# First sparse FFN of a two-layer block: gate and up products whole in fp32, rings of six buffers

## What was changed

The gate and up products of the first FFN read the fp32 rows and fp32 weights directly: one product per half of the contraction in place of three. The copies that split the rows and the gate-up weights into a rounded value and a remainder go. ScalarE copies the turned rows once, into a ring of three. The down product stays as it was. Rings of rows and results go from four to six places, and the store issued after load b is that of block b-10. VectorE copies every result, where ScalarE took every other one. The sixteen scatters of the last pair but one move from the start of first_experts to the end of the attention phase.

```diff
-    RING, LAG = 4, 6
+    RING, LAG, TURNED = 6, 10, 3
...
-    gu = sb("gu_high", [P, E0, KT, GU0], F32R), w["gu_low"]
...
-    hT = [half[:].rearrange("p k (b t) -> p b k t", b=2) for half in routing.hT]
+    xT = sb("xT", [P, TURNED, KT, P])
...
         def store(b):
-            sp.wait_ge(y_ready[b % 2], b // 2 + 1)
+            sp.wait_ge(y_ready, b + 1)
...
         for k in range(routing.T):
-            routing.scatter(pool, LAST - 1, 1 - B, k, rows_by_expert)
-        for k in range(routing.T):
             routing.scatter(pool, LAST, B, k, rows_by_expert)
...
         def gate_up(b, e):
-            pe.wait_ge(hT_ready, b + 1)
-            if b < E0:
-                pe.wait_ge(gu_split, b // EACH + 1)
+            pe.wait_ge(xT_ready, b + 1)
             if b >= 2:
                 pe.wait_ge(gated_ready, b - 1)
-            products = [(k, a, c) for k in range(KT) for a, c in HALVES]
-            for k, a, c in products:
-                last = nc.tensor.matmul(gu_banks[b % 2][:, 0:GU0], hT[a][:, b % 2, k, :], gu[c][:, bass.ds(e, 1), k, :],
-                                        start=((k, a, c) == products[0]), stop=((k, a, c) == products[-1]))
+            for k in range(KT):
+                last = nc.tensor.matmul(gu_banks[b % 2][:, 0:GU0], xT[:, b % TURNED, k, :], w["gu"][:, bass.ds(e, 1), k, :],
+                                        start=(k == 0), stop=(k == KT - 1))
             last.then_inc(gu_ready, 1)
...
         def copy_x(b):
             act.wait_ge(tr_ready, b + 1)
-            nc.scalar.copy(hT[0][:, b % 2], tr_banks[b % 2][:, 0:C].rearrange("p (k t) -> p k t", k=KT)).then_inc(high_ready, 1)
+            if b >= TURNED:
+                act.wait_ge(gu_ready, b - TURNED + 1)
+            nc.scalar.copy(xT[:, b % TURNED], tr_banks[b % 2][:, 0:C].rearrange("p (k t) -> p k t", k=KT)).then_inc(xT_ready, 1)
...
-            if i >= 2 and i % 2:
-                copy_y(i - 2)
...
-        def low_x(b):
-            dve.wait_ge(high_ready, b + 1)
-            nc.vector.tensor_tensor(hT[1][:, b % 2], tr_banks[b % 2][:, 0:C].rearrange("p (k t) -> p k t", k=KT), hT[0][:, b % 2],
-                                    ALU.subtract).then_inc(hT_ready, 1)
...
-        low_gu(0)
         routing.low(dve, LAST, banks[0])
...
-            if i + 2 < BLOCKS0:
-                low_x(i + 2)
             if 1 <= i <= BLOCKS0:
                 low_h(i - 1)
-            if i >= 2 and i % 2 == 0:
+            if i >= 2:
                 copy_y(i - 2)
...
             step(STEPS - 1, 1, None, adds=False, look=False)
+            for k in range(routing.T):
+                routing.scatter(pool, STEPS - 2, 0, k, rows_by_expert)
```

More of the change, by code:

```diff
@@ L376, in first_experts @@
     table_ready = sem("table_ready")
-    gu_high_ready = sem("gu_high_ready")
-    gu_split = sem("gu_split")
     down_high_ready = sem("down_high_ready")
@@ L383, in first_experts @@
     weight_ready = sem("weight_ready")
-    high_ready = sem("high_ready")
-    hT_ready = sem("hT_ready")
+    xT_ready = sem("xT_ready")
     gu_ready = sem("gu_ready")
@@ L392, in first_experts @@
     down_ready = sem("down_ready")
-    y_ready = [sem("y_ready_0"), sem("y_ready_1")]
+    y_ready = sem("y_ready")
     y_stored = [sem(f"y_stored_{r}") for r in range(RING)]
@@ L450, in transpose_x @@
             if b >= 2:
-                pe.wait_ge(hT_ready, b - 1)
+                pe.wait_ge(xT_ready, b - 1)
             for k in range(KT):
@@ L478, in project_down @@
             if b >= 2:
-                pe.wait_ge(y_ready[b % 2], b // 2)
+                pe.wait_ge(y_ready, b - 1)
             for i, (a, c) in enumerate(HALVES):
@@ L494, in _ @@
         pe.wait_ge(table_ready, 1)
+        pe.wait_ge(weights_loaded, 16 * 2)
         transpose_x(0)
@@ L525, in copy_h @@
             nc.scalar.copy(h[0][0:I0, b % 2], h_banks[b % 2][0:I0, 0:P]).then_inc(high_h_ready, 1)
[L527 to L535, removed]
         def high_down(piece):
@@ L539, in high_down @@
             nc.scalar.copy(down[0][0:I0, at], w["down"][0:I0, at]).then_inc(down_high_ready, 1)
-        act.wait_ge(weights_loaded, 16 * 2)
-        high_gu(0)
         routing.high(act, LAST, banks[0])
@@ L547, in _ @@
         for piece in range(1, PIECES):
-            high_gu(piece)
             high_down(piece)
@@ L584, in copy_y @@
                 dve.wait_ge(y_stored[b % RING], 16 * (b // RING))
-            nc.vector.tensor_copy(y[:, b % RING], y_banks[b % 2][:, 0:C]).then_inc(y_ready[b % 2], 1)
+            nc.vector.tensor_copy(y[:, b % RING], y_banks[b % 2][:, 0:C]).then_inc(y_ready, 1)
         chain = Chain(dve, look, 0)
         chain.start(0)
[L590 to L593, removed]
         def low_down(piece):
@@ L683, in _ @@
         for piece in range(1, PIECES):
-            low_gu(piece)
             low_down(piece)
-        low_x(0)
-        low_x(1)
         for i in range(BLOCKS0 + 2):
@@ L2697, in program @@
             wf["router_low"] = early.enter_context(nc.sbuf_tensor("router0_low", tables["router0"], F32R))
-            for name, shape in {"gu": [P, E0, KT, GU0], "down": [P, E0, C]}.items():
-                wf[name], wf[f"{name}_low"] = place_twice(early, f"{name}0", shape)
+            wf["gu"] = early.enter_context(nc.sbuf_tensor("gu0", [P, E0, KT, GU0], F32))
+            wf["down"], wf["down_low"] = place_twice(early, "down0", [P, E0, C])
             xout0 = early.enter_context(nc.sbuf_tensor("x_first", [P, 2, 2, C], F32))
```

## What the kernel has to compute

```python
logits = x @ gate_weight.T                     # x: layer-normed tokens [4096, 256]
probs = softmax(logits)
top_vals, top_idx = top_k(probs, 8)
# keep the leading ones whose cumulated share is under 0.8 (at least one), renormalise
combine = sum(one_hot(top_idx, 32) * rw[..., None], axis=1)

def body(acc, params):
    w_gu, w_d, ce = params                     # [192, 256], [256, 96], weight of the expert
    gu = x @ w_gu.T
    g, u = split(gu, 2, axis=-1)               # 96 each
    h = silu(g) * u
    return acc + h @ w_d.T * ce[:, None]
```

## The kernel as it stood

| quantity | value |
|---|---|
| median of three runs | 2742.94 us |
| profiled execution, its own time | 2746.32 us |
| its span in the trace | 2744.5 us |
| TensorE matmul busy | 2137.2 us (78%) |
| VectorE busy | 1828.7 us (67%) |
| ScalarE busy | 1216.2 us (44%) |
| GpSimd busy | 1069.7 us (39%) |
| DMA, mean over the span | 123 GB/s |

### Profiler output for the unedited kernel

How to read it: one execution, slowest core, us unless ns; L and a number is a source line. 1 busy time by engine, 2 the same in 40 slices (tenths; PEclk the granted TensorE clock), 3 DMA queues, 4 the chain that set the end, 5 groups by cost and what they waited for, 6 DMA issues and landing times. The chain is left out here.

```text
span 2744.5 us, 58262 instructions
## 1 busy us (share of the span) xinstructions
PE 2137.2 (78%) x15684; PEld 1880.7 (69%) x15684; DVE 1828.7 (67%) x5151; ACT 1216.2 (44%) x3865; POOL 1069.7 (39%) x1237
## 2 busy tenths in 40 slices
PE   5577777428778888844888888888888888749988
PEld 4456555327677777634887878787878888649977
DVE  5576767555665555525777777777778777576656
ACT  3111111224334444424666666566656666644422
POOL 3256666550100000026654545454545451140044
PEclk8677777659789999976999999999999999969999
DMA  9876666244334444453322222222222220243354
GB/s 321 311 266 246 232 237 234 84 161 142 105 115 146 146 143 144 141 184 50 53 52 49 51 48 53 49 52 46 52 49 51 52 47 17 90 139 115 124 175 146
DMA packets 222509, 337.31 MB, mean 123 GB/s; under 512 B 27707, under 2 KB 156347, under 8 KB 221115
## 3 DMA queue, kind: packets, MB, share of 16 engines
q1 hardware_dynamic: 168691, 241.20, 26.5%
q0 software_dynamic: 53504, 92.32, 14.2%
HBM read 139.68 MB, written 193.74 MB: 121 GB/s over the span
## 5 line engine op out<-in xcount | busy, mean ns | idle before, releaser
L1869 ACT ACTIVATE ga_probs<-bank,ga_bias 128x128 f32<-128x128 f32 (+1 forms) x512 | 215.6, 435 | 247.7 <-DVE ga_bias L2008 247.5
L320 POOL DMA_INDIRECT first_rows_by_expert<-rf_rows,rf_idx x256 | 264.9, 1035 | 79.9 <-issue 79.9
L444 POOL COPY fe_weight<-fe_xb 128x1 f32 x288 | 57.2, 199 | 544.9 <-DMA fe_xb<-first_rows_by_expert 487.1
L464 PE MATMUL bank<-gu_low,rf_hT_high 128*128 x576 | 184.3, 320 | 90.0 <-DVE fe_gated L574 48.6
L1638 POOL DMA_INDIRECT ga_even_sum<-first_results_by_expert,ga_places_now x128 | 223.5, 1746 | 63.0 <-issue 37.2
L574 DVE SCALAR_TENSOR_TENSOR fe_gated<-fe_silu,fe_weight,bank 128x96 f32<-128x96 f32 x288 | 90.3, 313 | 235.2 <-ACT fe_silu L519 234.1
L1731 PE MATMUL bank<-ga_kr,ga_q 128*128 128x128 f32 (+1 forms) x1024 | 214.2, 333 | 18.3 <-issue 13.2
L464 PEld LDWEIGHTS bank<-gu_low,rf_hT_high 128*128 128x128 f32 x576 | 115.4, 200 | 143.2 <-issue 143.1
L1638 POOL DMA_INDIRECT ga_odd_sum<-first_results_by_expert,ga_places_now x128 | 193.9, 1515 | 39.0 <-issue 38.4
L1877 ACT ACTIVATE ga_probs<-ga_probs,ga_rinv 128x128 f32<-128x128 f32 (+1 forms) x512 | 208.1, 468 | 0.0
L519 ACT ACTIVATE fe_silu<-bank 128x96 f32<-128x96 f32 x288 | 72.3, 251 | 306.4 <-PE bank L464 306.4
(11 more groups left out here) (379 smaller groups left out, 7660.3 us busy)
## 6 DMA issues: line engine op xcount, KB each, us to landing
rows_by_expert<-zeros SPq DMA_DIRECT2D x8, 9472.0 KB, 35.2
fe_xb<-first_rows_by_expert SPq DMA_DIRECT2D x288, 144.0 KB, 2.1
first_results_by_expert<-fe_y SPq DMA_DIRECT2D x288, 128.0 KB, 2.0
ex_xb<-rows_by_expert SPq DMA_DIRECT2D x80, 128.0 KB, 2.0
results_by_expert<-ex_y SPq DMA_DIRECT2D x80, 128.0 KB, 1.7
gu<-in_gu SPq DMA_DIRECT2D x1, 6144.0 KB, 20.8
gu<-in_gu SPq DMA_DIRECT2D x4, 1408.0 KB, 10.4
first_rows_by_expert<-zeros SPq DMA_DIRECT2D x33, 144.0 KB, 1.8
```

Of the source, the lines that this page charges most:

```text
L320: self.nc.gpsimd.indirect_dma_start(out=by_expert[:, :], out_offset=bass.IndirectOffsetOnAxis(ap=self.idx[:, b, k, s:s + 1], axis=0), in_= ...
L464: last = nc.tensor.matmul(gu_banks[b % 2][:, 0:GU0], hT[a][:, b % 2, k, :], gu[c][:, bass.ds(e, 1), k, :], start=((k, a, c) == products[0] ...
L1869: last = nc.scalar.activation(probs[:, r, c], s[:, c], ACT.Exp, bias=bias[:, r, tile:tile + 1], accum_out=rsum[:, r, tile:tile + 1])
```

## Forecast, written ahead of the run

The prediction took TensorE to set the pace in the first FFN, at 1.97 us a block. From 2743 us it took 101 for the loop and added 8 for the start: 2650 us, range 2610 to 2710.

## Measured

New time over old: 0.974, so faster.

The kernel after takes 2672.84 us (median of four runs, 2669.35 to 2677.54) against 2744.39 us of before, measured beside it (four runs). The ratio is 0.974, with a 95% interval of 0.972 to 0.976: about 72 us less.

What follows compares the result with a forecast made beforehand.

Steps and rivals of the forecast that it cites:

- The hole is the read, not data: First FFN: about 0.57 us a block ahead of the first gate-up product is issue, where TensorE reads the expert number.
- The products cost the same, the hole shrinks: First FFN block: six rounded products 0.69 us, two whole 0.64; 12 to 8 instructions let the sequencer hide most of the hole.
- 101 us from the loop: First FFN loop: a block falls from 1.97 to about 1.62 us; 0.35 saved, times 288, is 101 us.
- The next limit is SyncE: First FFN: after TensorE the DMA issuer limits; load about 0.95 us, store about 0.4 more, near 1.4 to 1.5 a block.
- The wider rings save nothing alone: First FFN: more places for rows and results save nothing by themselves, since the products hardly wait for loads.
- A later start, 8 us net: Start of first FFN: moved scatters delay the handover, 11 us lost; dropping the first weight split gives back about 3.

## Review

### Why the prediction was right, and which of its steps failed

The change takes 72 us off: 2744.39 to 2672.84 us, ratio 0.974 (0.972 to 0.976). The forecast was 2650 us, faster, within 2610 to 2710. The direction, the stage and the cost at the start were right. The saving in the loop was put at 101 us and measured 82, and the statement that the wider rings save nothing was wrong. That the sum came out near owes something to luck: it took a pace that the rings make possible and gave the rings no part.

**The main cause.** Two limits lay close together on each block of the first FFN, and the change lowered both. One is TensorE's own order of work: twelve products and a hole of 0.54 us a block in which its sequencer reads the expert's number and works out addresses. The other is the chain that feeds it: a result is copied, its store issued, then the next load, then the rows land. Lowering the first alone (the change with four places and the store six blocks behind, as before) left 26 of the 72 us; lowering the second alone (six places and the store ten behind, twelve products) gave 16 us; both together give 72. In us of the loop, from one profile each: 35, 14 and 82. The 30 us of the time beyond the sum (33 of the loop) come only when both limits move.

**The hole is the read, not data: right.** The forecast took the hole ahead of each block's gate-up products for the read of the expert's number. With the expert's number a constant of the program, and nothing else changed, the hole vanished and the old kernel took 56 us less. With VectorE's subtraction left out, so that TensorE waited for ScalarE's copy alone, it stayed (0.58 us) and the ratio was 0.997; with six places as well, 0.996 against 0.993 with the places alone. So removing the split won next to nothing. The read's own record is 0.30 us long, and from its start to the first gate-up weight load pass 0.87 us; the rest is register work, a range check and the address, all of which the constant took away with the read. The Trainium skill, Perfetto Trace Analysis, Sequencer Loop, says that instructions for the engine are pushed into a queue, while control instructions are executed by the sequencer itself. By that, a queue runs dry during such a read unless enough work lies in it; the trace agrees, since the hole stands just where the read does and goes with it.

**The products cost the same, the hole shrinks: right, with a size off.** The gate-up part takes 0.75 us with six rounded products and 0.75 us with two whole ones, from the first product to the turn behind it. The forecast had 0.69, which it took from the weight loads (the products are 0.75), and 0.64. The records of the whole products start 0.16 us apart, so 0.33 a product as forecast, but the first one takes 0.10 more. The forecast let the sequencer run ahead and hide most of the hole. It did run ahead: the read itself got no shorter, but starts 0.39 us ahead of the last down product's weight load in place of 0.18. The hole went from 0.54 to 0.29 us, about half and not most of it. Whether the longer products or the fewer instructions bring the read forward was not separated.

**101 us from the loop: too large, 82 measured.** The forecast took 0.35 us off each of 288 blocks, from one block of 1.97 us to 1.62. The first 49 blocks did give 0.345 us each. The last 205 gave 0.28 (1.98 to 1.70), and the 33 in which VectorE also finds result places gave 0.21 (2.88 to 2.66); that stretch had been treated like the others.

**The next limit is SyncE: right, but it is nearer than forecast.** The forecast put the issue of a load and a store at 1.4 to 1.5 us a block. The queue shows 1.61: 0.39 from the load to the store and 1.22 from the store to the next load, 0.79 of it to read the row's number and form the address. That last figure comes from the kernel after with the first rows of the blocks as constants, where a load followed its store after 0.43 us. That kernel took 2657.93 us, 15 to 19 less than the change, at 1.635 us in the last 205 blocks. SyncE's 1.61 us and TensorE's own 1.62 (the median with constant rows) lie level, so each long store or late landing costs time: with the reads 31 of the later blocks took over 1.8 us, without them none. This is most of what the term missed: 205 x 0.065 = 13 us of the 19.

**"The wider rings save nothing alone": wrong, and the largest error.** With four places and the store six behind, the changed kernel took 2722.25 us, a ratio of 0.991 (0.989 to 0.992) to the old kernel where the full change has 0.974. The reason given was that the products hardly waited for loads, 2.6 us in 300. That was true at the old pace only. With the store six behind, the load of block b+7 is issued 1.56 us after result b starts to be copied and lands 2.3 us later, 3.9 us in all, though its place had been free for 3.9 us or more. Three blocks of 1.97 us cover that, three of 1.60 only just, and each late landing then costs time. Even at the old pace rings alone were worth 16 us. The forecast's 1.62 us a block is a pace that only the wider rings and the later store allow (1.88 without them).

**A later start, 8 us net: right in sum.** The forecast had 11 us of later handover, less 3 for the dropped weight split. The first silu came at 608.7 us, not 601.1, 7.6 us later. The sixteen scatters moved ahead of the handover, so that GpSimd's first work of the new phase went from 535.8 to 545.3 us, and the 37.2 us of padding writes behind it, already as long as the scatters, began at 563.4 in place of 555.6. The move was not run by itself, nor was the dropped split, and other profiles of the kernel after with one thing altered have the first silu at 610.5 and 614.3.

**The rest.** 7.6 - 81.8 - 2.9 = -77.1 us is the difference of the two profiled spans; the last term lies in the later phases, which the change does not touch, and this stretch took 1542 to 1550 us in the eight profiles. VectorE's copying of every result was not run by itself either.

### What to carry to other kernels

An engine that waits little for its loads shows only that the load chain is as quick as the engine is now. Before forecasting a faster engine, add up the chain from the freed buffer, or the store that stands before the load in the same queue, to the landed data, and compare it with the depth of the ring times the new time of a block. A read of a number into a register, with the address made from it, cost the reading engine 0.8 to 0.9 us here: count such reads on the DMA-issuing engine too, where they sit between the issues and carry no name in the list of waits.

### What was not expected of the hardware

- A register read with its address work took 0.79 us on SyncE, more than the load (0.33) and the store (0.42) it stood between, and left a hole of 0.54 us on TensorE. The read's own record is 0.27 us long on SyncE and 0.30 on TensorE.
- TensorE's lost time for late rows hardly shows in its list of waits: 0.8 us in 300, where taking SyncE's reads away shortened the later blocks by 0.06 us each, 13 us in all.
- Two kernels with four places ran at nearly the same pace for different reasons: twelve rounded products without the read at 1.82 us a block, two whole ones with the read at 1.88. Both had quick blocks (1.34 and 1.60 us in the quickest tenth) and waited for rows in others.
- One fp32 product of 192 columns took about as long as three rounded ones: 0.75 us for two against 0.75 us for six, at a granted clock of 1.00 (the 2.4 GHz level) in both kernels from 800 to 1100 us.
